# The tail of a graph network on one core: three row passes put into one block pipeline, and the last projection woven into the feed-forward steps

### What does this kernel compute?

```
def _L1_gnn_ref / _gnn_layer(x = layernorm(x)):        # z below
    ...                                                  # agg, denom: attention sums over edges
    out = agg / denom + (z @ Wskip + bskip)
    y = z + gelu(out)                                    # exact gelu
    return layernorm(y) * gamma + beta
x = x + that
def _L1_ffn_ref(z = layernorm(x)):                      # 3125 rows, k = 1562, kk = 1561
    weights = z @ wr + br
    sel_idx = top_k(weights, k)[:kk]
    y = gelu(z[sel_idx] @ w1 + b1) @ w2 + b2             # 256 -> 1024 -> 256, tanh gelu
    processed = zeros.at[sel_idx].set(y * weights[sel_idx])
    return processed + z
x = x + that
```

### What does the change do?

The load of X is cut into five chunks; the skip projection and the first row pass become one pipeline over blocks, written out without loops. The product stays in PSUM and is added from there; the bias is added on GpSimd to the divided sums, and the sum with Z goes from GpSimd to VectorE. In the second pass VectorE makes the sum with X for odd blocks, GpSimd for even ones. The second `project` goes: ScalarE norms the rows within the last part, TensorE turns them between the products of the first two feed-forward steps, ScalarE copies the turned rows ahead of its gelus, and VectorE makes the routing weights by a product and a reduction. Counting begins when all weights are there. The three small products for ties stand before and inside the last step but one, instead of before three steps. The bias of the second feed-forward product goes from VectorE to GpSimd.

```diff
-                sp.dma_start(X[:, :, :], rows(x2_d)).then_inc(x_in, 16)
...
-            project("skip", Z, KC, [(aw_skip, D)], lambda dve, b, po, chain, at: nc.vector.tensor_tensor(
-                skip[:, bass.ds(b, 1), :], po[:, 0:D].unsqueeze(1), ab_skip[:, :].unsqueeze(1), ALU.add), 0,
-                norm_of=X, meanwhile=route_loads)
...
+                EDGES = [0, 2, 7, 12, 18, BLOCKS]
...
+                    for c in range(len(EDGES) - 1):
+                        sp.dma_start(X[:, EDGES[c]:EDGES[c + 1], :], rows(x2_d, EDGES[c + 1])[:, EDGES[c]:EDGES[c + 1], :])\
+                            .then_inc(x_back[c], 16)
+                        if c == 0:
+                            load_broadcast(sp, beta[:, :], a["L1_gnn_beta"], norm_in)
+                            load_broadcast(sp, gamma[:, :], a["L1_gnn_gamma"], norm_in)
...
+                @block.tensor
+                def _(pe):
+                    def turn(b):
+                        if b >= BLOCKS:
+                            return
+                        pe.wait_ge(z_set, b + 1)
+                        wait_count(pe, zt_set, b - 1)
+                        for c in range(KC):
+                            last = nc.tensor.transpose(pt[b % 2][:, c, :], Z[:, b, c * P:(c + 1) * P], ident[:, :])
+                        last.then_inc(z_turned, 1)
+
+                    turn(0)
+                    turn(1)
+                    for b in range(BLOCKS):
+                        pe.wait_ge(zt_set, b + 1)
+                        wait_count(pe, out_set, b - 1)
+                        for c in range(KC):
+                            last = nc.tensor.matmul(po[b % 2][:, 0:D], zt[:, b % 2, c, :], aw_skip[:, c, :], start=(c == 0),
+                                                    stop=(c == KC - 1))
+                        last.then_inc(product, 1)
+                        turn(b + 2)
+
+                @block.scalar
+                def _(act):
+                    def normed(b):
+                        act.wait_ge(x_back[chunk_of(b)], 16)
+                        nc.scalar.activation(Z[:, b:b + 1, :], X[:, b:b + 1, :], ACT.Identity, scale=scale[:, b:b + 1],
+                                             bias=shift[:, b:b + 1]).then_inc(z_set, 1)
+
+                    def copy_turned(b):
+                        act.wait_ge(z_turned, b + 1)
+                        wait_count(act, product, b - 1)
+                        nc.scalar.activation(zt[:, b % 2, :, :], pt[b % 2][:, :, :], ACT.Copy).then_inc(zt_set, 1)
+
+                    def gelu(b):
+                        act.wait_ge(out_set, b + 1)
+                        nc.scalar.activation(skip[:, b:b + 1, :], skip[:, b:b + 1, :], ACT.Gelu).then_inc(gelu_set, 1)
+                    normed(0)
+                    normed(1)
+                    for b in range(BLOCKS):
+                        copy_turned(b)
+                        if b + 2 < BLOCKS:
+                            normed(b + 2)
+                        if b >= 2:
+                            gelu(b - 2)
+                    gelu(BLOCKS - 2)
+                    gelu(BLOCKS - 1)
...
                     def add_skip(b):
-                        dve.wait_ge(divided, b + 1)
-                        nc.vector.tensor_tensor(
-                            skip[:, one(b), :].rearrange("p o (n d) -> p (o n) d", d=HD),
-                            skip[:, one(b), :].rearrange("p o (n d) -> p (o n) d", d=HD),
-                            by_block[:, one(b), :].rearrange("p o (n d) -> p (o n) d", d=HD + 1)[:, :, 0:HD], ALU.add)\
-                            .then_inc(out_set, 1)
+                        dve.wait_ge(biased, b + 1)
+                        dve.wait_ge(product, b + 1)
+                        nc.vector.tensor_tensor(skip[:, b:b + 1, :].rearrange("p o (n d) -> p (o n) d", d=HD), values(b),
+                                                po[b % 2][:, 0:D].rearrange("p (n d) -> p n d", d=HD), ALU.add).then_inc(out_set, 1)
+
+                    def add_z(b):
+                        dve.wait_ge(gelu_set, b + 1)
+                        nc.vector.tensor_tensor(skip[:, b:b + 1, :], skip[:, b:b + 1, :], Z[:, b:b + 1, :], ALU.add)\
+                            .then_inc(y_set, 1)
 
...
+                    def add_x(b):
+                        dve.wait_ge(scaled, b + 1)
+                        dve.wait_ge(shifted, b + 1)
+                        nc.vector.tensor_tensor(X[:, b:b + 1, :], X[:, b:b + 1, :], skip[:, b:b + 1, :], ALU.add)\
+                            .then_inc(x_dve, 1)
+
...
+                    divide(0)
+                    divide(1)
+                    divide(2)
+                    for b in range(BLOCKS + 5):
+                        if b < BLOCKS:
+                            add_skip(b)
+                        if b + 3 < BLOCKS:
+                            divide(b + 3)
+                        if 0 <= b - 4 < BLOCKS:
+                            add_z(b - 4)
+                        if 0 <= b - 5 < BLOCKS:
+                            look(b - 5)
...
-                    for b in range(2 * LAG):
-                        times_gamma(b)
-                    with dve.Fori(2 * LAG, BLOCKS) as b:
-                        times_gamma(b)
-                        look_x(b - 2 * LAG)
-                    for b in range(BLOCKS - 2 * LAG, BLOCKS):
-                        look_x(b)
+                    nc.vector.sem_inc(ends_ready, 1)
+                    dve.wait_ge(norm_in, 16 * 2)
+                    for b in range(BLOCKS + 3):
+                        if b < BLOCKS:
+                            times_gamma(b)
+                        if 0 <= b - 1 < BLOCKS and (b - 1) % 2:
+                            add_x(b - 1)
+                        if 0 <= b - 3:
+                            look_x(b - 3)
...
                 @block.gpsimd
                 def _(pool):
-                    with pool.Fori(0, BLOCKS) as b:
-                        pool.wait_ge(gelu_set, b + 1)
-                        nc.gpsimd.tensor_tensor(skip[:, one(b), :], skip[:, one(b), :], Z[:, one(b), :], ALU.add)\
-                            .then_inc(y_set, 1)
-
-                        nc.gpsimd.tensor_tensor(X[:, one(b), :], X[:, one(b), :], beta[:, :].unsqueeze(1), ALU.add)\
+                    for b in range(BLOCKS):
+                        pool.wait_ge(divided, b + 1)
+                        nc.gpsimd.tensor_tensor(values(b), values(b), ab_skip[:, :].rearrange("p (n d) -> p n d", d=HD), ALU.add)\
+                            .then_inc(biased, 1)
+                        if b == 0:
+                            pool.wait_ge(norm_in, 16 * 2)
+                        pool.wait_ge(z_set, b + 1)
+                        nc.gpsimd.tensor_tensor(X[:, b:b + 1, :], X[:, b:b + 1, :], beta[:, :].unsqueeze(1), ALU.add)\
                             .then_inc(shifted, 1)
-                    with pool.Fori(0, BLOCKS) as b:
+                    for b in range(0, BLOCKS, 2):
                         pool.wait_ge(shifted, b + 1)
                         pool.wait_ge(scaled, b + 1)
-                        nc.gpsimd.tensor_tensor(X[:, one(b), :], X[:, one(b), :], skip[:, one(b), :], ALU.add)\
-                            .then_inc(x_set, 1)
+                        nc.gpsimd.tensor_tensor(X[:, b:b + 1, :], X[:, b:b + 1, :], skip[:, b:b + 1, :], ALU.add)\
+                            .then_inc(x_pool, 1)
 
...
-            project("route", Z, KC, [(wr, 1)], lambda dve, b, po, chain, at: nc.vector.tensor_tensor(
-                weight[:, bass.ds(b, 1)], po[:, 0:1], br[:, :], ALU.add), 0, norm_of=X, save_t=zt_all)
 
 
...
+                TIE_AT = PAIRS - 2
+                WOVEN = 2
+
+                def woven(n):
+
+                    return min(2 + 2 * FC * n, BLOCKS)
+                assert woven(WOVEN) == BLOCKS and WOVEN < TIE_AT and FC % 2 == 0
 
                 @block.tensor
                 def _(pe):
-                    nc.tensor.transpose(pw[0:BLOCKS, 0:P], weight[:, :], ident[:, :]).then_inc(w_turned, 1)
-
-                    def step(n, blocks=2):
+                    def turn(b):
+                        if b >= BLOCKS:
+                            return
+                        pe.wait_ge(z_set, b + 1)
+                        wait_count(pe, zt_set, b - 1)
+                        for c in range(KC):
+                            last = nc.tensor.transpose(pt[b % 2][:, c * P:(c + 1) * P], Z[:, b, c * P:(c + 1) * P], ident[:, :])
+                        last.then_inc(z_turned, 1)
+
+                    def step(n, blocks=2, weave=False, ties=False):
+                        if weave:
+                            pe.wait_ge(zt_set, 2 * n + 2)
                         for h in range(FC):
+                            if ties and h == FC // 2:
+                                share_top()
                             wait_count(pe, h_gelu, FC * n + h - 3)
                             for c in range(KC):
```

(180 more changed lines are left out.)

38 lines of the change are left out of this document (6 added, 32 removed).

### Where does the old version spend its time?

How to read it: one execution, slowest core, us unless ns; L and a number is a source line. 1 busy time by engine, 2 the same in 40 slices (tenths; PEclk the granted TensorE clock), 3 DMA queues, 4 the chain that set the end, 5 groups by cost and what they waited for, 6 DMA issues and landing times. The chain is left out here.

```text
span 2102.5 us, 37018 instructions
## 1 busy us (share of the span) xinstructions
PE 1602.6 (76%) x9101; PEld 1165.2 (55%) x9102; DVE 1318.9 (63%) x2759; ACT 659.0 (31%) x1613; POOL 746.7 (36%) x786
## 2 busy tenths in 40 slices
PE   4499999699880299991096788888888886309998
PEld 3366777466570166661085455555555554309887
DVE  8797666322262022224476888999899994885943
ACT  4555555400041122220021232333223333446332
POOL 7200000030005411115402777777777770573000
PEclk9699999899865599996598799999999998756999
DMA  5345321165711211212424777777777763000001
GB/s 150 37 157 193 125 112 69 47 233 189 269 60 61 80 65 62 65 62 70 139 76 143 224 221 208 210 219 210 205 211 217 212 191 113 0 1 33 0 0 61
DMA packets 117345, 262.89 MB, mean 125 GB/s; under 512 B 23998, under 2 KB 67251, under 8 KB 116795
## 3 DMA queue, kind: packets, MB, share of 16 engines
q0 software_dynamic: 41856, 133.37, 22.1%
q1 hardware_dynamic: 66703, 119.38, 16.9%
q10 hardware_dynamic: 8652, 8.43, 1.3%
HBM read 198.02 MB, written 63.49 MB: 124 GB/s over the span
## 5 line engine op out<-in xcount | busy, mean ns | idle before, releaser
L1866 PE MATMUL a_pm<-a_msg,a_oh 128*128 128x264 f32 x832 | 282.9, 454 | 0.1
L1809 POOL DMA_INDIRECT early<-kv_d,src_i x198 | 222.3, 1123 | 167.9 <-POOLq L1733 107.8
L1936 ACT ACTIVATE a_total<-a_pm x416 | 162.4, 390 | 358.7 <-PE a_pm L1866 318.8
L1843 PE MATMUL a_pq<-a_Q,a_oht 128*128 x1248 | 202.3, 296 | 43.6 <-DVE a_oht L2006 23.7
L1843 PEld LDWEIGHTS a_pq<-a_Q,a_oht 128*128 128x128 bf16 x1248 | 124.3, 101 | 132.9 <-issue 100.8
L311 PE MATMUL b_pc<-G,X 128*128 128x384 bf16 x925 | 196.4, 326 | 0.0
L582 ACT ACTIVATE X<-b_pb 128x400 bf16<-128x400 f32 x296 | 148.6, 504 | 116.0 <-PE b_pb L922 115.6
L754 DVE TENSOR_TENSOR early<-iota_k,slot_key 128x1600 bf16<-128x1600 bf16 x148 | 146.6, 990 | 54.7 <-PE b_pb L922 54.5
L922 PE MATMUL b_pb<-early,oh_b 128*128 128x200 bf16 x1184 | 155.8, 253 | 16.3 <-DVE early L754 11.2
L1809 POOL DMA_INDIRECT X<-kv_d,src_i x130 | 145.2, 1117 | 39.6 <-issue 39.0
L1866 PEld LDWEIGHTS a_pm<-a_msg,a_oh 128*128 128x128 f32 x832 | 133.4, 202 | 31.2 <-issue 5.8
(11 more groups left out here) (402 smaller groups left out, 3147.3 us busy)
## 6 DMA issues: line engine op xcount, KB each, us to landing
cg_d<-X SPq DMA_DIRECT2D x33, 800.0 KB, 3.3
c_ring<-cg_d SPq DMA_DIRECT2D x33, 800.0 KB, 4.4
a_dlrow<-dlr_d SPq DMA_DIRECT2D x26, 512.0 KB
m_w<-in_L_ffn_W SPq DMA_DIRECT2D x16, 512.0 KB, 9.8
zs_d<-zero SPq DMA_DIRECT2D x7, 1024.0 KB, 6.4
m_zin<-zs_d SPq DMA_DIRECT2D x56, 128.0 KB, 2.1
y_d<-m_y POOLq DMA_DIRECT2D x56, 128.0 KB, 2.0
kv_d<-a_kv SPq DMA_DIRECT2D x26, 260.0 KB, 2.0
```

What stands on the lines that cost most here:

```text
L1809: pool.indirect_dma_start(kvr[g % KV // 2][:, g % 2, :], None, kv_d[:, :], bass.IndirectOffsetOnAxis(ap=src_i[:, g:g + 1], axis=0))\
L1843: done = nc.tensor.matmul(pq[p % PQ][:, k, :], oht[:, i % 2, 2 * j + k, :], q_rows[:, m * D:][:, bass.ds(where[k], D)], start=(k == 0 and ...
L1866: nc.tensor.matmul(pm[:, bass.ds(banks["at"][k % 8], VW)], oh[:, k, :], msg[:, s % MSGS, :], start=False, stop=False, skip_group_check=Tru ...
L1936: nc.scalar.activation(total[:, bass.ds(banks["to"][k % 8], VW)], pm[:, bass.ds(banks["of"][k % 8], VW)], ACT.Copy).then_inc(taken, 1)
```

### How fast was the old version?

| what | before |
|---|---|
| time, median of 3 runs | 2105.16 us |
| the profiled execution's own time, and its span | 2104.1 us, 2102.5 us |
| busy in the span: TensorE, VectorE, ScalarE, GpSimd | 76%, 63%, 31%, 36% |
| X loaded back, first norm | issued 1762.05, 1775.73 |
| first row pass begins (VectorE) | 1808.05 |
| second row pass: its last statistics end | 1882.7 |
| granted TensorE clock, 1780 to 1800, 1820 to 1900, 1900 to 1920, 1940 to 2080 | 0.98, 0.50, 0.50, 1.00 |
| ScalarE: norm of a block, copy of a turned block, gelu of a feed-forward product, load of a table | 0.59, 0.37, 0.47, 1.28 us |
| VectorE: the 26 counts together | 93.7 us |

### What was predicted before the run?

In the tail each stage waits for the whole one before; only the feed-forward products are bound by TensorE. Gains 30 + 18 - 1 - 2 = 45 us gave 2060 us, 2044 to 2078 in 8 of 10 cases.

### Faster or slower?

Faster: a run takes 2.4% less time than it did.

The changed kernel takes 2055.68 us (median of four runs, 2052.34 to 2063.18) against 2106.65 us for four runs of the kernel before on the same chip: a ratio of 0.9764, 95% interval 0.9732 to 0.9795, or 51 us less. The ratio is an estimate over all the runs; the quotient of the two medians is 0.9758. The profiled execution took 2055.77 us, its span 2053.8 us.

A forecast was written before the change was run, and what follows sets the result against it.

The forecast's parts named there:

- Load, projection and first pass: Tail after the attention sum: three stages in a row become one pipeline over 26 blocks, 64 us for 94, gain 30.
- the period of a block: New first pass: VectorE gets a third two-operand add beside GpSimd's stretched adds; 1.9 to 2.3 us a block, 1.73 before.
- the 54 that were summed: Merged pipeline: 54 us for its blocks, plus 10 us for the first chunk, filling and draining.
- The second row pass: Half its final adds move from GpSimd to VectorE, already nearly full: no gain, perhaps 1 us lost.
- The route projection goes: The 32 us stage before feed-forward goes; its norms and copies return inside the first two feed-forward steps: gain 18 us.
- its own terms, 15 and 5: First feed-forward step, carrying 16 blocks: 15 us of ScalarE beside 5 us of its own, so about 22 us.
- The output leaves in the last 14 us: End of the kernel: output is sent in the last 14 us instead of 33, which may leave 2 us.
- The strongest way to the other side: ScalarE, first pass and woven steps: table reloads of 1.28 us add 67 and 41 us, about 2168 us; slower overall 0.03.
- the two large terms: Gains forecast in the tail: 30 us from the merged pipeline, 18 us from the route projection going as a stage.

### Why was the prediction right?

The forecast was 2060 us, in a range of 2044 to 2078; measured were 2055.68, a ratio of 0.9764 (0.9732 to 0.9795). The tail was a row of parts that waited for each other, and the change runs two of them under others. That is the cause of the gain, and it was measured by taking it back. With the skip products made first and the row pass behind them, the stretch from the end of the attention sum to the first statistics took 93.2 us, against 56.4 in the changed kernel and 94.0 before, and the whole kernel 2090.75 us (about 5 us of that belong to a sum that then reads on-chip memory instead of PSUM, TensorE's result memory). With the turning (transposing) of all normed rows put in front of the feed-forward steps, the last part took 197.6 us to its last product, against 183.9 in the changed kernel and 209.5 before, and the whole kernel 2070.82 us. So some 45 us of gain hang on the two overlaps: 13.7, and the 36.8 by which the first stretch grew less those 5. Most of the other gain is a turning with fewer instructions, 11.9 us.

Point by point:

- *Load, projection and first pass, 94 us, become one pipeline of 64 us.* The right mechanism; the size was 56.4. The first norm starts 4.4 us after the attention sum instead of 14.1, because it waits for two blocks of the reloaded rows X and not for all 26, and the projection runs under the pass. The term that was mis-sized is the period of a block: forecast 1.9 to 2.3 us, measured 1.755, which over 26 blocks is 8 us from the 54 that were summed. The forecast took the two adds that GpSimd keeps and VectorE's add as stretched beside each other, and let a third two-operand operation on VectorE lengthen the old 1.73 us. In the steady part only one of the three is stretched: the division, 0.83 us. The sum that takes one operand from PSUM is 0.40 us although GpSimd is busy beside it, and the sum with Z (the normed rows) is 0.41 us, since it begins where GpSimd waits for the division. With that PSUM operand replaced by one in on-chip memory, the sum took 0.56 us, and the period grew to 1.93 us. So the operand's place is worth 0.18 us of the 0.32 us between the forecast's 2.08 (54 us over 26 blocks) and the 1.755. The gap into which the sum with Z falls is worth more than the rest, 0.45 us: in the kernel with the product made first, where both sums read on-chip memory, the period was 2.38 us while the sum with Z took 0.85 us, and 1.93 us once it took 0.41. The forecast's 2.08 lay between, and it foresaw neither saving. The Trainium skill, page "SBUF — State Buffer", section "Who interferes with whom", says that a VectorE instruction with two inputs in SBUF (on-chip memory) contends with a GpSimd instruction that reads SBUF, and one with at most one SBUF input, outside the two-port modes, does not. By that rule the sum from PSUM is free of GpSimd, and these traces agree: 0.40 us, against 0.56 with both operands in SBUF.
- *The second row pass, up to the next statistics, gains nothing, perhaps loses 1 us.* 27.1 us became 27.9. Half of the final sums left GpSimd for VectorE, which had no room.
- *The route projection goes and its work returns in two feed-forward steps, a gain of 18 us.* The gain was 25.6, for two reasons. The two steps with the turning woven in took 34.2 us (1858.74 to 1892.9), not 39: the forecast priced the first by ScalarE's durations, at 22 us (its own terms, 15 and 5, make 20), and it took 18.8, most of it TensorE's products and turns in a row. And the slow start of the old feed-forward was left out of the sum: its first step took 16.9 us (1918.74 to 1935.60) instead of 13.84, since the granted clock was at the lower level there, 0.50 (1.2 GHz), until about 1924, while the woven steps run at 1.00 (2.4 GHz) from about 1860 on. Of the 25.6 us, 13.7 came back when the turning was put in front of the steps; the other 11.9 are almost all the leaner turning itself, 20.6 us for the 26 blocks instead of 32.3, with no product of one column and no second copy; which of these counts most was not measured.
- *The output leaves in the last 14 us, which may cost 2 us.* It cost 7.7 us, and this step of the prediction was the weakest. The direction was right, but the forecast did not multiply 25 stores by the time between two of them. They follow each other every 0.9 us, so from 2027 on, when the coefficients that scale the results are ready, they need 22 us, and TensorE had only 12 left. With the ties (rows of equal weight at the limit of the selection), which the coefficients wait for, settled one step earlier, and nothing else changed, the span ended 6.0 us after the last product instead of 14.3, and the kernel took 2047.87 us. The largest counts had been ready since 1996.2; VectorE waited 21.4 us for the first product of the ties, so that room was there.
- *The strongest way to the other side, a table load on ScalarE at every change between Gelu and Identity or Copy, put at 108 us.* It did not occur. From the first norm to the end the changed kernel loads three tables, each once, as the groups by line show (busy us, mean ns, idle before):

```profile
L2235 ACT ACT_TABLE_LOAD x1 | 1.3, 1283 | 0.0
L2247 ACT ACT_TABLE_LOAD x1 | 1.3, 1283 | 0.0
L2478 ACT ACT_TABLE_LOAD x1 | 1.3, 1283 | 0.0
```

The Trainium skill, page "ScalarE: Activation LUTs", section "Table sets: the hidden batching unit", says that cheap functions such as copy and identity stand in every set. By that rule no load was due, and the trace agrees: one load at 1283 ns for all 26 gelus that alternate with norms and copies.

The sum came out near the time in part by luck: two errors to one side, 7.6 us in each of the two large terms, were met by 5.7 us at the end. The tail's 54.9 us in the two traces and the 51 us of the medians differ by less than the end of the unchanged part before the tail moves from one execution to the next (1760.85 to 1773.49 us).

### What carries over to other kernels?

When a stage only feeds the next one block by block, price the merged pipeline by the fullest engine's time from start to start, and not by durations from a stage where another engine stretched them: VectorE's sum with the skip product took 0.94 us before and 0.40 us in the pipeline. An operand that already lies in PSUM may be read there by the next sum instead of being copied out first. When something small that releases all of the output moves later, multiply the number of stores by the time between two of them and compare it with what is left behind that point.

### What did the runs show of the hardware that had not been expected?

The end of the attention sum, in code that is the same in all six profiled kernels, came between 1760.85 and 1773.49 us. In the later ones TensorE's granted clock is lower for a longer time near the end of that part. Here are the windows of 1756 to 1762 us, first of the kernel before, then of the changed one (us; busy us and count of TensorE, its weight loads, VectorE, ScalarE and GpSimd; granted clock, DMA share, GB/s).

```profile
1756.00:1762.00 6.00, 4.80 (x25) 3.18 (x24) 0.71 (x1) 3.27 (x9) 0.00 (x0) 1.00 0.00 0
```

```profile
1756.00:1762.00 6.00, 6.00 (x21) 4.05 (x20) 3.46 (x5) 2.35 (x6) 0.00 (x0) 0.59 0.00 0
```

In the window where TensorE has the higher of its two levels (1.00, 2.4 GHz) for the whole time, the attention sum is nearly done; where it has mostly the lower one (0.50, 1.2 GHz), TensorE is busy throughout with 21 products instead of 25 and the sum ends 6.2 us later. That the clock is the whole of that difference is argued and not shown. A difference of a few microseconds between two kernels' spans is therefore read from the stretch that was changed, not from the spans.

The clock also stood at 0.50 through the whole turning when that stood alone, 20.6 us (in a window of 5 us there TensorE was busy for 4.29), and through the whole route projection of before, 32.3 us. With products woven in, the first of them at 1858.74, it was 0.54 in the window from 1859 and 1.00 in the next, as two rows of the changed kernel show. Where the first product stood behind the turning alone, at 1870.65, the clock was still 0.50 up to 1875 and 1.00 from 1876 on; in the kernel before, with the first product at 1918.91, it was 0.50 up to 1924 and 1.00 from 1925 on.

```profile
1859.00:1860.00 1.00, 1.00 (x4) 0.78 (x4) 0.79 (x2) 0.98 (x2) 1.00 (x3) 0.54 0.00 0
1860.00:1861.00 1.00, 1.00 (x7) 0.88 (x6) 1.00 (x2) 0.99 (x2) 1.00 (x2) 1.00 0.00 0
```
